# Six local-attention layers on one core: a shifted load of x, the feed-forward weights loaded later, the layer loop cut inside the feed-forward, and a square moved from GpSimd to ScalarE

## The edit

x is loaded into `xin` with its second half already moved down by one row, in two DMAs, and row 0 of that half is cleared once at the start; the turn of x on TensorE becomes one transpose. The feed-forward weights of a layer are loaded behind the value copies of that layer's fourth batch, and no longer at the end of the layer before. The body of the layer loop is cut in two, `into_feed_forward` and `out_of_feed_forward`; the loop now begins and ends inside the feed-forward's first group, and layer 0's attention stands ahead of it. ScalarE squares the guess `y` into `l_yy` (a new stage, behind the copy of the output heads), and GpSimd's Newton step multiplies by that square instead of multiplying by `y` twice.

```diff
             def take_x(ly, b, k):
-                sp.dma_start(xin[:, k], one(Y, b)).then_inc(ld_xin[k], 16)
+                x = one(Y, b)
+                sp.dma_start(xin[:, k, 0:HALF], x[:, 0:HALF]).then_inc(ld_xin[k], 16)
+                sp.dma_start(xin[1:, k, HALF:], x[0:S - 1, HALF:]).then_inc(ld_xin[k], 16)
...
             def serve_layer(ly, last):
                 for b in range(4):
+                    if b == 2:
+                        sp.wait_ge(f["y_done"], upto(0, ly * 4))
+                        apart(sp)
                     for q in range(2):
                         move_values(ly, b, b % 2, q)
...
+                load_feed_forward(ly)
                 with sp.Fori(2, B // 2 - 1) as i:
...
                     for b in range(2):
                         take_x(ly + 1, b, b)
-                    sp.wait_ge(f["y_done"], upto(0, (ly + 1) * 4))
-                    apart(sp)
-                    load_feed_forward(ly + 1)
...
-            load_feed_forward(0)
...
+            pool.memset(xin[0:1, :, HALF:], 0.0).then_inc(preset, 1)
...
                 def l_norm(u, b, j):
-                    pool.wait_ge(l["guessed"], upto(ub, u + 1))
-                    pool.tensor_tensor(t, l_s[:, k], y, ALU.mult).then_inc(l["newton"], 1)
-                    pool.wait_ge(l["newton"], upto(3 * ub, 3 * u + 1))
-                    pool.tensor_tensor(t, t, y, ALU.mult).then_inc(l["newton"], 1)
+                    pool.wait_ge(l["squared"], upto(ub, u + 1))
+                    pool.tensor_tensor(t, l_s[:, k], l_yy[:, k], ALU.mult).then_inc(l["newton"], 1)
...
                 def l_turn_x(u, b, j):
-                        pe.matmul(bank[0:HALF, 1, 256:384], x[:, 0:HALF], ident, start=True, stop=True)
-                        pe.matmul(bank[HALF:, 1, 256:384], x[:, HALF:], shift_t, start=True, stop=True)\
-                          .then_inc(l["x_turned"], 1)
+                        pe.transpose(bank[:, 1, 256:384], xin[:, j // 4], ident).then_inc(l["x_turned"], 1)
...
+                def l_square_guess(u, b, j):
+                    k = j % 2
+                    act.wait_ge(l["guessed"], upto(ub, u + 1))
+                    act.activation(l_yy[:, k], l_y[:, k], ACT.Square).then_inc(l["squared"], 1)
...
-                return Pipeline(act, [(3, l_log), (2, l_copy_v), (3, l_guess), (7, l_copy_o), (6, l_copy_prob), ...
+                return Pipeline(act, [(3, l_log), (2, l_copy_v), (3, l_guess), (7, l_copy_o), (3, l_square_guess), (6, l_copy_prob), ...
...
             first.start(*range(3, UNROLL))
+            into_feed_forward(0, first)
             with pe.Fori(0, LAYERS - 1) as ly:
-                rest_of_layer(ly, attention(ly), attention(ly + 1))
-            rest_of_layer(LAYERS - 1, attention(LAYERS - 1), None)
+                out_of_feed_forward(ly, attention(ly + 1))
+                into_feed_forward(ly + 1, attention(ly + 1))
+            out_of_feed_forward(LAYERS - 1, None)
```

More of the change, by code:

```diff
@@ L215, in build @@
         l_y = sb("l_y", [128, 2, 8])
+        l_yy = sb("l_yy", [128, 2, 8])
         l_t = sb("l_t", [128, 8])
@@ L267, in build @@
         l = stage_sems("l_", core.replace("sub_done ", "") + "w_high_done w_split "
-                 "x_turned x_high_done x_split qk_proj v_proj rot_done sq_done ss_done floored logged guessed newton rn_done "
+                 "x_turned x_high_done x_split qk_proj v_proj rot_done sq_done ss_done floored logged guessed squared newton rn_done "
                  "add_done qk_done qk_turned qkT_done v_done o_turned oT_done out_done res_done")
@@ L428, in _ @@
             pool.memset(m_p[:, :, EXPERTS:], -1.0)
-            pool.memset(l_ss[:, :, :, 1:], 1e-24).then_inc(preset, 1)
+            pool.memset(l_ss[:, :, :, 1:], 1e-24)
+            pool.memset(xin[0:1, :, HALF:], 0.0).then_inc(preset, 1)
             pool.wait_ge(preset, 1)
@@ L535, in l_norm @@
                     y, t = l_y[:, k], l_t[:]
-                    pool.wait_ge(l["guessed"], upto(ub, u + 1))
-                    pool.tensor_tensor(t, l_s[:, k], y, ALU.mult).then_inc(l["newton"], 1)
-                    pool.wait_ge(l["newton"], upto(3 * ub, 3 * u + 1))
-                    pool.tensor_tensor(t, t, y, ALU.mult).then_inc(l["newton"], 1)
-                    pool.wait_ge(l["newton"], upto(3 * ub, 3 * u + 2))
+                    pool.wait_ge(l["squared"], upto(ub, u + 1))
+                    pool.tensor_tensor(t, l_s[:, k], l_yy[:, k], ALU.mult).then_inc(l["newton"], 1)
+                    pool.wait_ge(l["newton"], upto(2 * ub, 2 * u + 1))
                     apart(pool)
                     pool.tensor_scalar(t, t, -0.5, 1.5, ALU.mult, ALU.add).then_inc(l["newton"], 1)
-                    pool.wait_ge(l["newton"], upto(3 * ub, 3 * u + 3))
+                    pool.wait_ge(l["newton"], upto(2 * ub, 2 * u + 2))
                     pool.tensor_tensor(l_rn[:, k], t, y, ALU.mult).then_inc(l["rn_done"], 1)
@@ L554, in attention, with feed_forward @@
                 return Pipeline(pool, [(4, l_norm), (3, l_add), (4, l_scale)], UNITS, UNROLL, 4)
-            def feed_forward(ly):
+            def feed_forward(ly, *groups):
                 fb = ly * 4
-                pool.wait_ge(ld_fw, (ly + 1) * (16 * FW_DMAS))
-                for g in range(4):
+                for g in groups:
                     yg = Y[:, 4 * g:4 * g + 4, :]
@@ L569, in feed_forward, with into_feed_forward, out_of_feed_forward @@
                                        ALU.add).then_inc(f["yb_done"], 1)
-            def rest_of_layer(ly, att, nxt):
+            def into_feed_forward(ly, att):
                 att.steady()
                 att.finish(0, 1, 2, 3)
-                feed_forward(ly)
+                pool.wait_ge(ld_fw, (ly + 1) * (16 * FW_DMAS))
+                feed_forward(ly, 0)
+            def out_of_feed_forward(ly, nxt):
+                feed_forward(ly, 1, 2, 3)
                 if nxt is not None:
@@ L798, in l_turn_x @@
                     if j % 4 == 0:
-                        x = xin[:, j // 4]
-                        pe.wait_ge(ld_xin[j // 4], (ly * B + b - j // 4) * 8 + 16)
+                        pe.wait_ge(ld_xin[j // 4], (ly * B + b - j // 4) * 16 + 32)
                         values_read(l_turn_x, b, 0)
-                        pe.matmul(bank[0:HALF, 1, 256:384], x[:, 0:HALF], ident, start=True, stop=True)
-                        pe.matmul(bank[HALF:, 1, 256:384], x[:, HALF:], shift_t, start=True, stop=True)\
-                          .then_inc(l["x_turned"], 1)
+                        pe.transpose(bank[:, 1, 256:384], xin[:, j // 4], ident).then_inc(l["x_turned"], 1)
                 high, low = (w[:].rearrange("p (t n) -> p t n", t=3) for w in (w_high, w_low))
@@ L904, in attention, with feed_forward @@
                 return Pipeline(pe, stages, UNITS, UNROLL, 4)
-            def feed_forward(ly, last):
+            def feed_forward(ly):
                 fb, ub = ly * 4, ly * UNITS
@@ L959, in feed_forward, with into_feed_forward @@
                 return f_shift, f_turn, f_hidden, f_out
-            def rest_of_layer(ly, att, nxt):
-                shift, turn_n, hidden, output = feed_forward(ly, nxt is None)
+            def into_feed_forward(ly, att):
+                shift, turn_n, hidden, _ = feed_forward(ly)
                 att.steady()
@@ L975, in rest_of_layer, with out_of_feed_forward @@
                 att.finish(6)
+                hidden(0, 1)
+            def out_of_feed_forward(ly, nxt):
+                shift, turn_n, hidden, output = feed_forward(ly)
                 for g in range(4):
@@ L984, in rest_of_layer @@
                         output(g - 1)
-                    hidden(g, 1)
+                        hidden(g, 1)
                     if g == 3 and nxt is not None:
@@ L1209, in l_copy_o @@
                                    bank[:, 6, 0:256], ACT.Copy).then_inc(l["oT_done"], 1)
-                return Pipeline(act, [(3, l_log), (2, l_copy_v), (3, l_guess), (7, l_copy_o), (6, l_copy_prob), (1, l_copy_x), (4, l_copy_qk), (5, l_exp), (1, l_square)], UNITS, UNROLL, 4)
+                return Pipeline(act, [(3, l_log), (2, l_copy_v), (3, l_guess), (7, l_copy_o), (3, l_square_guess), (6, l_copy_prob), (1, l_copy_x), (4, l_copy_qk), (5, l_exp), (1, l_square)], UNITS, UNROLL, 4)
             def feed_forward(ly):
@@ L1241, in rest_of_layer, with out_of_feed_forward @@
                 att.finish(6)
+                gelu(0, 1)
+            def out_of_feed_forward(ly, nxt):
+                copy_n, gelu = feed_forward(ly)
                 for g in range(4):
@@ L1246, in rest_of_layer @@
                         gelu(g, 0)
-                    gelu(g, 1)
+                        gelu(g, 1)
                     if g == 3 and nxt is not None:
@@ L1672, in feed_forward, with into_feed_forward @@
                 return f_stats, f_norm, f_gated, f_residual
-            def rest_of_layer(ly, att, nxt):
-                stats, norm, gated, residual = feed_forward(ly)
```

(7 more changed lines are left out.)

## The program it belongs to

```python
def shift_tokens(t):                      # second half of the columns comes from the row before
    a, s = jnp.split(t, 2, -1)
    s = jnp.pad(s, ((0, 0), (1, 0), (0, 0)))[:, :-1]
    return jnp.concatenate([a, s], -1)

def attn_layer(x, Wqkv, qs, ksc, Wo):     # 16 heads of 64, windows of 32 rows
    q, k, v = heads(x @ Wqkv)
    q = rotary(l2norm(q) * qs); k = rotary(l2norm(k) * ksc)
    return local_attention(q, k, v) @ Wo  # a window sees itself and the window before

def ffn_layer(x, g, bln, W1, b1, W2, b2):
    a, gate = jnp.split((layernorm(x) * g + bln) @ W1 + b1, 2, -1)
    return a * gelu(gate) @ W2 + b2

for i in range(6):
    x = attn_layer(shift_tokens(x), Wqkv[i], q_scale[i], k_scale[i], Wo[i]) + x
    x = ffn_layer(shift_tokens(x), ln_g[i], ln_b[i], W1[i], b1[i], W2[i], b2[i]) + x
```

## Where the time went without the edit

| | before |
|---|---|
| runs (us) | 2389.98, 2393.64, 2394.75 |
| median (us) | 2393.64 |
| profiled execution: its own time (us) / its span (us) | 2385.23 / 2383.4 |
| mean granted TensorE clock | 0.968 |
| busy: TensorE matmul / VectorE / ScalarE / GpSimd | 93% / 72% / 66% / 59% |
| share of TensorE in the chain that ended last | 74% |
| longest group on GpSimd: add of the rotated halves, 384 times (us) | 494.4 |

### Its profile

How to read it: one execution, slowest core, us unless ns; L and a number is a source line. 1 busy time by engine, 2 the same in 40 slices (tenths; PEclk the granted TensorE clock), 3 DMA queues, 4 the chain that set the end, 5 groups by cost and what they waited for, 6 DMA issues and landing times.

```text
span 2383.4 us, 105405 instructions
## 1 busy us (share of the span) xinstructions
PE 2211.0 (93%) x36645; PEld 1694.9 (71%) x36645; DVE 1725.2 (72%) x4617; ACT 1563.0 (66%) x5192; POOL 1412.3 (59%) x2638
## 2 busy tenths in 40 slices
PE   6998699998999979999799998999988999889998
PEld 4775277776888658886578875788756888578885
DVE  4777788886777657786577865677756788568884
ACT  3554455565888548886478873788746888468883
POOL 3443611115888538885378863688726888278882
PEclk9998899998999989999999999999998999999999
DMA  3000000011111112111111111211102111021110
GB/s 98 0 0 1 0 1 0 0 48 43 49 39 40 31 42 54 40 40 33 43 50 40 40 29 34 63 40 39 34 21 71 40 39 38 14 50 40 40 38 22
DMA packets 107749, 82.51 MB, mean 35 GB/s; under 512 B 26422, under 2 KB 100292, under 8 KB 107588
## 3 DMA queue, kind: packets, MB, share of 16 engines
q1 hardware_dynamic: 107588, 80.46, 12.9%
HBM read 21.94 MB, written 1.05 MB: 10 GB/s over the span
## 4 chain that ended last, share of the span: by engine, by line
PE 74%; DVE 4%; issue 4%; SPq 2%; ACT 1%; POOL 1%; DMA 0%; DVEq 0%; ACTq 0%; POOLq 0%
PE bank L814 14%; PE bank L831 9%; PE bank L898 7%; PE bank L878 6%; PE bank L858 6%; PE bank L823 6%; PE bank L888 4%; PE bank L841 3%; PE bank L850 2%; PE bank L749 2%; PE bank L955 2%; PE bank L944 2%; PE bank L945 2%; PE bank L738 2%; PE bank L597 1%
## 5 line engine op out<-in xcount | busy, mean ns | idle before, releaser
L530 POOL TENSOR_TENSOR l_qk<-l_rot 128x512 f32<-128x512 f32 x384 | 494.4, 1287 | 134.0 <-PE bank L831 60.6
L1202 ACT ACTIVATE l_qkT<-bank 128x512 f32<-128x512 f32 x384 | 229.8, 599 | 278.2 <-PE bank L831 278.2
L1580 DVE TENSOR_TENSOR l_rot<-bank,l_tab 128x512 f32<-128x512 f32 x384 | 265.0, 690 | 197.8 <-ACT l_sq L1186 197.8
L551 POOL TENSOR_TENSOR l_qk<-l_qk,l_rn 128x512 f32<-128x512 f32 x384 | 400.9, 1044 | 0.9
L1166 ACT ACTIVATE prob<-bank,peak 128x64 f32<-128x64 f32 x1536 | 355.0, 322 | 1.3 <-DVE peak L1602 1.3
L814 PE MATMUL bank<-w_high,xs_part 128*128 128x512 f32 x768 | 351.8, 458 | 3.2 <-DVE xs_part L1571 2.8
L1186 ACT ACTIVATE l_sq<-bank 128x512 f32<-128x512 f32 x384 | 237.1, 617 | 55.9 <-PE bank L814 44.8
L1584 DVE TENSOR_TENSOR l_rot<-bank,l_tab 128x512 f32<-128x512 f32 x384 | 261.5, 681 | 0.0
L831 PE MATMUL bank<-const,l_qk 128*128 128x128 f32 x1536 | 255.2, 289 | 5.3 <-POOL l_qk L551 5.2
L1594 DVE TENSOR_REDUCE l_ss<-l_sq 128x8 f32<-128x512 f32 x384 | 259.8, 677 | 0.2
L898 PE MATMUL bank<-l_wo,l_oT 128*128 128x128 f32 x1536 | 239.0, 279 | 0.0
(11 more groups left out here) (202 smaller groups left out, 5374.8 us busy)
## 6 DMA issues: line engine op xcount, KB each, us to landing
stash<-l_v SPq DMA_DIRECT2D x768, 65.0 KB, 2.0
early<-in_L_ffn_Wqkv_dram SPq DMA_DIRECT2D x36, 256.0 KB, 3.2
xin<-Y SPq DMA_DIRECT2D x96, 64.0 KB, 1.8
l_wo<-in_L_ffn_Wo_dram SPq DMA_DIRECT2D x6, 512.0 KB, 3.8
f_w<-in_L_ffn_W_dram SPq DMA_DIRECT2D x6, 341.0 KB
out_dram<-X SPq DMA_DIRECT2D x4, 256.0 KB, 2.3
f_w<-in_L_ffn_W_dram SPq DMA_DIRECT2D x6, 128.0 KB
l_oT<-in_L_xattn_Wkv_dram SPq DMA_DIRECT2D x1, 512.0 KB, 6.1
```

The costliest lines, as they stand in the source:

```text
L530: pool.tensor_tensor(l_qk[:, k], l_rot[:, k, 0], l_rot[:, k, 1], ALU.add).then_inc(l["add_done"], 1)
L551: pool.tensor_tensor(v, v, l_rn[:, k, :, None].broadcast_to([128, 8, L_DIM]), ALU.mult).then_inc(l["qk_done"], 1)
L1580: dve.tensor_tensor(l_rot[:, k, 0].rearrange("p (q h n) -> p q h n", q=2, h=4), bank[:, 0, :].rearrange("p (q h n) -> p q h n", q=2, h=4), ...
```

## On the chip

New time over old: 0.9639, so faster.

The changed kernel takes 2304.77 us (median of four runs, 2303.89 to 2306.69), the kernel before, run beside it, 2391.81 us. The ratio is 0.9639, with a 95% interval of 0.962 to 0.9658: 86 us less. The direction and all three places of the gain were forecast, the size was not; the range ended at 2318 us.

The account below looks back on a forecast made before the run. The prediction took TensorE, nearly all matmuls, to bound the steady loop at 3.60 us a unit. It summed 2393.6 - 25 (turn) - 35 (boundaries) + 5 (competing loads) to about 2339 us, range 2318 to 2374.

Parts of the forecast that it names:

- all three places of the gain: Turn of x in the steady loop, about 25 us; weight loads and loop jump at the layer boundaries, 35 us together.
- 35 us were forecast for the layer boundaries: Between layers: moving weight loads and jump saves near 7 us at each of five boundaries, 35 us.
- 4.4 + 3.3 + 2 - 2.5, near 7 us, at each of five: Layer boundary: 4.44 us TensorE wait behind weight loads, 3.27 us issue stall at the jump, 2 more, less 2.5 remaining.
- the 2.5 us that were to remain in the feed-forward: Jump moved into the feed-forward, where engines wait anyway: 2 to 3 us of it was left there per boundary.
- the 2 us for what comes behind the stalls: TensorE after idling at a boundary: idling costs clock, three matmuls taking 1.58 us against 0.89 us later; 2 us entered.
- The turn: Steady loop: one transpose replaces two fp32 matmuls, saving about 0.3 us a batch over some 84 batches, about 25 us.
- The square: ScalarE gains one small operation per unit, GpSimd loses one; it should fit ScalarE's 0.66 us wait and bring nothing itself.
- The strongest way to the other side: Steady loop: square delays GpSimd's norm, 0.2 us over 336 units costs 67 us, ending near 2406 us; slower overall 0.07.
- The 5 us for weight loads that compete with the value copies in the loop: Steady loop: moved weight loads compete with stash copies, 0 to 3 us a layer, entered as 5 us lost.

Follow-up runs that it names:

- run 161: Not a label of a run: the words read "Over the whole run 161 packets of instructions came before", a packet count for the kernel before the change.

## Review

### Why the prediction was wrong in its size, and right in its places

**The main cause.** The starts of the layers gave 61.7 us (the first eight slots of the six layers, 273.9 to 212.2 us), where 35 us were forecast for the layer boundaries. Two stalls of TensorE made them up, and they are separate. The feed-forward weight loads stood ahead of the value copies: put back alone, they cost 34.9 us; moved alone in the kernel before, they gave 30.4 us. The jump of the layer loop stood at the start of the attention's steady loop: put back alone it cost 21.5 us, moved alone it gave 26.1 us. The rest of the gain is the turn of x, 23.2 us when put back alone.

**The step that failed** is the sum at a boundary, "4.4 + 3.3 + 2 - 2.5, near 7 us, at each of five": 4.4 us of TensorE's wait for the value copies, 3.3 us in which it stood at the jump, 2 us for the low clock behind both, less 2.5 us of the jump that would remain in the feed-forward. The first eight slots of layers 1 to 4 gained 13.5 us each. Two terms of the sum were wrong.

**The first wrong term** is the 2.5 us that were to remain in the feed-forward. The stretch from a layer's last unit to the next layer's first sums to 261.2 us before, without the jump in it, and to 261.5 us with it, five times. With the jump alone put back it is 259.1 us, which would make 0.6 us for each of four jumps; but with the turn alone put back, and the jump in this stretch, it is 259.1 us as well. So at most about 0.6 us a jump remained, and that is not clear of scatter.

**The second wrong term** is the 2 us for what comes behind the stalls. At the jump ScalarE stands too, twice, and TensorE then waits for ScalarE's copy of the probabilities. The timeline of the kernel before behind the jump:

```profile
1189.43 0.21 ACT L1192 ACTIVATE l_y<-l_s 128x8 f32<-128x8 f32 x1 [2.63 <-issue]
...
1191.63 0.39 ACT L1179 ACTIVATE l_v<-bank 128x256 f32<-128x256 f32 x1 [1.99 <-issue]
...
1193.27 0.28 PE L878 MATMUL bank<-l_v,probT 64*32 64x65 f32 x1 [0.90 <-ACT probT L1174]
```

ScalarE stands 2.63 and 1.99 us on issue, and TensorE, 0.90 us idle, gets on with the next unit's values only at 1193.27 us; its own last work before the jump had started at 1186.99 us. And TensorE's clock is low behind each of the two stalls. Three stretches of the kernel before at this boundary, and the first slots of a layer after (us, busy time of each engine, granted clock, DMA share, GB/s):

```profile
core 0: us, PE busy (x) PEld busy (x) DVE busy (x) ACT busy (x) POOL busy (x), PEclk, DMA share, GB/s
1177.50:1184.30 6.80, 4.74 (x77) 3.88 (x78) 2.02 (x6) 1.86 (x6) 1.04 (x5) 0.50 0.45 119
1184.40:1191.10 6.70, 3.43 (x84) 2.70 (x82) 2.84 (x7) 2.11 (x7) 2.29 (x2) 1.00 0.49 134
1191.30:1198.00 6.70, 5.80 (x54) 4.63 (x54) 2.99 (x7) 3.98 (x15) 3.81 (x10) 0.50 0.01 2
```

```profile
1424.08:1456.10 32.02, 28.12 (x502) 21.57 (x500) 22.76 (x52) 23.34 (x82) 20.79 (x39) 1.00 0.26 72
```

The granted clock was 0.50, the lower of TensorE's two levels (1.2 and 2.4 GHz), for 6.8 us behind the wait for the value copies and for 6.7 us behind the jump, and 1.00 between them. Of the 13.5 us a boundary, 4.4 and 3.3 us are the two stalls themselves and about 0.5 us is the cheaper turn. Taking off the 0.9 us for ScalarE as well, an estimate of some 4 us is left for the clock, twice what was forecast. In the changed kernel only a short piece of this is left: layers 2, 4 and 5 have 3.4 us at the lower level early on (0.50 from 1140.60 to 1143.80 us), and their first eight slots take 35.1 us, where layers 1 and 3 take 33.6 us.

Told by parts: the jump was entered with 3.3 us less 2.5 us and a share of the 2 us, and 21.5 to 26.1 us over four jumps are 5.4 to 6.5 us each. The loads were entered with 4.4 us and the other share, and 30.4 to 34.9 us over five boundaries are 6.1 to 7.0 us each. The count was off in the other direction: five stash waits, but four jumps, since the last layer was entered without one.

**What was right.** The turn: 25 us forecast for the steady loop, 20.8 us less measured in the 72 turns of the steady stretches with all parts together, 23.2 us for the kernel when it alone was put back. The loop is bound by TensorE: a layer's 48 steady units, with 12 turns, took 3.4 us less in layers 1 to 4, 0.28 us a turn. The square: forecast as bringing nothing, and no difference of the whole kernel shows when it is put back (ratio to before 0.9621 against 0.9639, with overlapping intervals). The strongest way to the other side, a loop through ScalarE and GpSimd that outgrows TensorE's 3.60 us, did not come: of the six units without a turn that the loop has written out, four take 3.60 to 3.61 us, one 3.65 us and one 4.00 us, and the last took 4.02 us before.

**What was not needed.** The 5 us for weight loads that compete with the value copies in the loop: no wait for a value copy is left in the changed kernel, and the steady stretch is 1063.9 us with the loads in it and 1065.1 us without.

**What stays open.** The parts put back one by one add to 34.9 + 21.5 + 23.2 - 4.3 = 75.3 us, the whole is 86 us. Each ratio is uncertain by about 5 us or more. Some 5.6 of the 11 us show in the traces, in the two slots of a layer that held the jump (from unit 6 to unit 8): they took 57.8 us before (layers 1 to 4) and 52.2 us with the jump alone put back. The loads' wait ahead of them is not the reason, since they took 57.5 us with the loads alone moved. The four dearer turns of the kernel before are 1.2 us of it. The clock differs too: with the jump alone put back the lower level lasted 3.4 us behind two of the four jumps and 6.8 us behind the others, with the loads alone moved 6.8 us behind all four. Why it ended sooner there, in a kernel that differs in the turn and the square, was not tested. The remaining 5 us are no more than the uncertainty of the ratios.

### What to carry to other kernels

A hardware loop's jump back is a place in the schedule like any other. Put it where the engines wait for one another anyway, and not where a pipeline fills: here that was worth 5 to 6 us a jump, for the same instructions in the same order. The same holds for a queue that issues in order: what is not urgent (weights for over 200 us later) goes behind what an engine is about to ask for. To price such a stall, read the time from the last work before it to the first full-speed unit behind it on all engines that take part, not one row's idle time.

### What the runs showed of the hardware

**The jump of the layer loop stalls several engines at once, with the weight loads just ahead of it or not.** The DMA queues of the kernel before from 1186 to 1193 us, around the jump; of the kernel with the jump alone put back from 1167.5 to 1174.5 us, around the same place; and of the changed kernel from 1387 to 1395 us, around the jump in its new place (packets, MB, share of 16 engines):

```profile
q1 hardware_dynamic: 454, 0.46, 25.6%
q14 instruction: 6, 0.05, 2.4%
q8 instruction: 2, 0.03, 2.0%
```

```profile
q1 hardware_dynamic: 583, 0.46, 25.1%
q8 instruction: 2, 0.03, 2.1%
q14 instruction: 4, 0.03, 1.6%
```

```profile
q8 instruction: 2, 0.03, 1.6%
q14 instruction: 2, 0.02, 0.7%
```

At the old place eight packets of instructions came in 7 us, and TensorE and ScalarE stood meanwhile; at the new place four in 8 us. With the weight loads moved away but the jump in its old place it was six, and TensorE stood 3.49 us all the same. The other transfers kept the DMA engines as busy there (25.1% against 25.6%), so it is not shown that the stall would be as long with idle DMA engines. Over the whole run 161 packets of instructions came before, 155 with the jump alone put back and 139 in the changed kernel. That the stall is the wait for these packets fits the times and was not tested by itself. The Trainium skill, "Runtime: NRT & Kernel Launch", section "Instruction fetch mechanics", says that a taken branch to a target outside the pages held makes the engine wait for a fetch; this case's traces fit that, with 3.3 to 3.5 us on issue at TensorE, and do not prove it. The same section gives this as one reason why kernels prefer full unrolling where possible; here the jump was made to cost at most about 0.6 us by its place alone.

**Behind two fp32 matmuls into the two halves of the columns the next product took longer.** In the chain of waits the bf16 mask product took 0.22 us behind them and 0.11 us behind the transpose; why was not tested.

**The unit loop runs a little slower inside the layer loop.** Its 48 steady units took 177.7 us in the layers inside the layer loop and 175.6 us in layer 0, which the changed kernel has outside; before, it was 181.1 us inside and 179.1 us in layer 5, the one outside. Nearly all of it is one slot of the eight: 4.00 us inside and 3.72 us outside in the changed kernel, 4.02 and 3.69 us before. It is 2 us a layer, and both kernels have one layer outside, so it is no part of the difference.
